# Two attention layers around a routed MLP: another order of the attention step, and GpSimd's normalisation ahead of the last tile's affine work

**Profile.** The page is one execution under the profiler, slowest core; times in us unless marked ns, Lnnn a source line. Parts: engine busy times, 40 slices in busy tenths (PEclk is TensorE's granted clock), DMA queues, the critical chain, the costliest instruction groups (busy, mean ns, idle before and its releaser), DMA issues.

```text
span 2341.6 us, 28869 instructions
## 1 busy us (share of the span) xinstructions
PE 2156.4 (92%) x10308; PEld 1800.7 (77%) x10308; DVE 1025.7 (44%) x1695; ACT 904.7 (39%) x1341; POOL 899.0 (38%) x761
## 2 busy tenths in 40 slices
PE   4799998999999999997899999999999985899995
PEld 3688887788888888886688888888888874678874
DVE  4688886432332332331222222222222125789885
ACT  3444534332222222231444444444444433354442
POOL 1222122510000000005465675675675652376685
PEclk8899999999999999998999999999999997899998
DMA  7122141520210201201343443443443432112211
GB/s 258 57 81 77 59 135 54 172 90 1 72 58 14 72 33 38 72 18 63 125 142 104 144 157 103 143 157 103 143 150 102 143 106 90 54 59 95 80 41 72
DMA packets 112708, 218.74 MB, mean 93 GB/s; under 512 B 36457, under 2 KB 36986, under 8 KB 112381
## 3 DMA queue, kind: packets, MB, share of 16 engines
q1 hardware_dynamic: 103452, 191.03, 24.9%
q0 software_dynamic: 9184, 26.76, 3.3%
HBM read 177.88 MB, written 39.88 MB: 93 GB/s over the span
## 4 chain that ended last, share of the span: by engine, by line
PE 74%; DVE 8%; POOL 6%; issue 5%; ACT 3%; DMA 2%; SPq 0%; POOLq 0%; DVEq 0%; ACTq 0%
PE bank L118 14%; PE bank L119 13%; PE bank L120 13%; PE pair L120 10%; PE pair L119 10%; PE pair L118 10%; POOL a_prob L470 1%; POOL order L1072 1%; POOL a_normed L505 1%; PE bank L818 1%; ACT x_tiles L549 1%; DVE a_top L644 1%; DMA ml_stage<-w_all 1%; PE pair L1329 1%; DVE a_mass L651 1%
## 5 line engine op out<-in xcount | busy, mean ns | idle before, releaser
L1288 DVE TENSOR_TENSOR ml_h<-pair,ml_h 128x512 fp32r<-128x512 f32 (+1 forms) x272 | 183.9, 676 | 1082.9 <-ACT pair L1170 1078.9
L1170 ACT ACTIVATE ml_h<-pair,ml_b 128x512 fp32r<-128x512 f32 (+1 forms) x272 | 184.0, 677 | 836.5 <-PE pair L120 832.3
L118 PE MATMUL bank<-ml_w,ml_h 128*128 128x512 f32 x1056 | 417.9, 396 | 33.8 <-DVE ml_h L1288 33.8
L120 PE MATMUL pair<-xt,ml_w 128*128 128x512 f32 (+1 forms) x1088 | 416.8, 383 | 0.0
L118 PE MATMUL pair<-xt,ml_w 128*128 128x512 f32 (+1 forms) x1088 | 416.8, 383 | 0.0
L119 PE MATMUL pair<-xt,ml_w 128*128 128x512 f32 (+1 forms) x1088 | 416.7, 383 | 0.0
L119 PE MATMUL bank<-ml_w,ml_h 128*128 128x512 f32 x1056 | 413.6, 392 | 0.0
L120 PE MATMUL bank<-ml_w,ml_h 128*128 128x512 f32 x1056 | 413.2, 391 | 0.0
L1065 POOL TENSOR_TENSOR ml_w<-ml_stage,ml_w 128x1024 fp32r<-128x1024 f32 x160 | 385.0, 2406 | 0.0
L118 PEld LDWEIGHTS bank<-ml_w,ml_h 128*128 128x128 f32 x1056 | 199.9, 189 | 76.9 <-DVE ml_h L1288 36.1
L118 PEld LDWEIGHTS pair<-xt,ml_w 128*128 128x128 f32 x1088 | 204.9, 188 | 40.7
(11 more groups left out here) (171 smaller groups left out, 3386.6 us busy)
## 6 DMA issues: line engine op xcount, KB each, us to landing
ml_stage<-w_all SPq DMA_DIRECT2D x160, 512.5 KB, 3.7
x_tiles<-x SPq DMA_DIRECT2D x24, 1024.0 KB, 5.7
a_res<-x SPq DMA_DIRECT2D x16, 1024.0 KB, 7.8
ml_other<-w_all SPq DMA_DIRECT2D x32, 256.5 KB, 5.9
ml_res<-x SPq DMA_DIRECT2D x8, 1024.0 KB, 5.6
x1s<-ml_res SPq DMA_DIRECT2D x8, 1024.0 KB, 4.3
x<-a_res SPq DMA_DIRECT2D x7, 1024.0 KB, 4.4
out<-a_res SPq DMA_DIRECT2D x7, 1024.0 KB, 4.5
```

Of the source, the lines that this page charges most:

```text
L118: pe.matmul(out, w[0], x[1], start=start, stop=False)
L120: return pe.matmul(out, w[1], x[0], start=False, stop=stop)
L1170: last = act.activation(dst, hid_bank[j % 2][:, 0:n], ACT.Relu, bias=b1[:, j:j + 1])
L1288: dve.tensor_tensor(h_hl[:, j % 2, 1, 0:n], hid_bank[j % 2][:, 0:n], h_hl[:, j % 2, 0, 0:n].bitcast(F32), ALU.subtract).then_inc(hid_ready, 1)
```

**Starting point.**

| what | before |
|---|---|
| time, median of 3 runs | 2345.39 us (2345.31 to 2346.07) |
| profiled execution | 2343.53 us, span 2341.6 us |
| PE busy over the span | 2156.4 us, 92% |
| DVE, ACT, POOL busy | 1025.7, 904.7, 899.0 us |
| 180 to 240 us (first layer): PE, DVE, POOL busy; clock | 58.61, 47.08, 13.74 us; 1.00 |
| 2120 to 2180 us (second layer): PE, DVE, POOL busy; clock | 56.93, 52.90, 37.72 us; 0.97 |
| 2180 to 2240 us (second layer): PE, DVE, POOL busy; clock | 53.94, 52.25, 46.68 us; 0.97 |

**Reference program.**

```python
def _layernorm(x, axis=-1, eps=1e-05):
    m = jnp.mean(x, axis=axis, keepdims=True)
    v = jnp.var(x, axis=axis, keepdims=True)
    return (x - m) / jnp.sqrt(v + eps)
...
    def _L1_xattn_ref(tgt, src, Wq, bq, Wk, bk, Wv, bv, Wo, bo):
        q = jnp.einsum('btd,hdk->bhtk', tgt, Wq) + bq[None, :, None, :]
        ...
        scores = jnp.einsum('bhtk,bhsk->bhts', q, k) * scale
        weights = jax.nn.softmax(scores, axis=-1)
        out = jnp.einsum('bhts,bhsk->bhtk', weights, v)
        ...
        return h @ Wo + bo
...
    x = x + jnp.tanh(g_xattn[0]) * _L0_xattn_ref(_layernorm(x, axis=-1), ctx_1024, ctx_1024, ...)
    x = x + jnp.tanh(g_ffn[0]) * _L0_ffn_ref(_layernorm(x, axis=-1), ...)
    x = x + jnp.tanh(g_xattn[1]) * _L1_xattn_ref(_layernorm(x, axis=-1), ctx_1024, ...)
    x = x + jnp.tanh(g_ffn[1]) * _L1_ffn_ref(_layernorm(x, axis=-1), ...)
```

**Modification.** The order of the step changes for both layers, and the tables that place scores, softmax, statistics and normalisation in it change with it; a use that a step lacks hands its work to the next one that is there (`placed`). The scores of the next tile are placed alike in both layers. In the second layer GpSimd does the four normalisations of the next tile's probabilities first and the scale, shift and sum of the last tile behind them; before, it did them the other way round. SyncE's part is untouched.

```diff
--- before.py
+++ after.py
@@ -1,5 +1,5 @@
 import math
-from collections import namedtuple
+from collections import defaultdict, namedtuple
 from contextlib import ExitStack
 
 import concourse.bass as bass
@@ -316,9 +316,9 @@
     res_loaded = [sem(f"{name}res_loaded{n}") for n in range(2)]
 
     QT, TURN, PV, XT, OUT = "qt", "turn", "pv", "xt", "out"
-    FULL_STEP = [(QT, 0), (QT, 1), (TURN, 0), (TURN, 1), (QT, 2), (TURN, 2), (TURN, 3), (PV, 0),
-                 (QT, 3), (TURN, 4), (TURN, 5), (PV, 1), (TURN, 6), (TURN, 7), (PV, 2),
-                 (XT, 0), (XT, 1), (PV, 3), (XT, 2), (XT, 3), (OUT, 0), (OUT, 1), (OUT, 2), (OUT, 3)]
+    FULL_STEP = [(QT, 0), (QT, 1), (QT, 2), (TURN, 0), (TURN, 1), (QT, 3), (TURN, 2), (TURN, 3), (PV, 0),
+                 (TURN, 4), (TURN, 5), (TURN, 6), (TURN, 7), (PV, 1), (PV, 2), (PV, 3), (XT, 0), (XT, 1),
+                 (OUT, 0), (XT, 2), (OUT, 1), (XT, 3), (OUT, 2), (OUT, 3)]
     NO_XT_STEP = [use for use in FULL_STEP if use[0] != XT]
     LAST_STEP = [use for use in NO_XT_STEP if use[0] != QT]
     OPENING = [(XT, i) for i in range(4)] + [(QT, i) for i in range(4)] + [(XT, i) for i in range(4)]
@@ -328,13 +328,30 @@
 
 
 
-    PRODUCED = {(TURN, 6): 0, (XT, 0): 1, (OUT, 0): 2, (OUT, 1): 3}
-    SCORES = {(PV, 2): 0, (PV, 3): 1, (OUT, 0): 2, (OUT, 2): 3}
-    EXPONENT = {(PV, 3): 0, (OUT, 0): 1, (OUT, 2): 2}
-    SUM = {(PV, 3): 0, (OUT, 0): 1, (OUT, 2): 2}
-    STATS = {(QT, 0): 0, (QT, 1): 1, (TURN, 1): 2, (QT, 2): 3}
-    NORM = {(TURN, 6): 0, (TURN, 7): 1, (PV, 2): 2, (XT, 0): 3}
-    LAST_NORM = {(TURN, 2): 0, (TURN, 3): 1, (PV, 0): 2, (TURN, 4): 3}
+    PRODUCED = {(TURN, 5): (0,), (PV, 2): (1,), (XT, 0): (2, 3)}
+    LAST_NORM = {(QT, 3): (0,), (PV, 0): (1,), (TURN, 5): (2,), (TURN, 6): (3,)}
+    if final:
+        SCORES = {(TURN, 5): (0,), (PV, 1): (1,), (XT, 0): (2,), (OUT, 1): (3,)}
+        EXPONENT = {(PV, 1): (0,), (XT, 1): (1,), (OUT, 2): (2,)}
+        SUM = {(PV, 2): (0,), (OUT, 1): (1,), (OUT, 2): (2, 3)}
+        STATS = {(QT, 0): (0,), (QT, 1): (1,), (TURN, 0): (2,), (TURN, 1): (3,)}
+        NORM = {(TURN, 6): (0,), (PV, 1): (1,), (PV, 3): (2,), (XT, 0): (3,)}
+    else:
+        SCORES = {(TURN, 5): (0,), (PV, 1): (1,), (XT, 0): (2,), (OUT, 2): (3,)}
+        EXPONENT = {(XT, 0): (0,), (XT, 1): (1,), (OUT, 2): (2,)}
+        SUM = {(XT, 0): (0,), (OUT, 0): (1,), (OUT, 1): (2,), (OUT, 3): (3,)}
+        STATS = {(QT, 0): (0, 1), (QT, 1): (2,), (QT, 2): (3,)}
+        NORM = {(TURN, 5): (0,), (TURN, 6): (1,), (PV, 3): (2, 3)}
+    MEAN, SHIFT = (TURN, 1), (TURN, 3)
+
+    def placed(table, plan):
+
+        found = defaultdict(tuple)
+        for use, groups in table.items():
+            at = FULL_STEP.index(use)
+            found[next(x for x in FULL_STEP[at:] if x in plan)] += groups
+        return found
+
     PEELED = 2
     LOOP_END = NT - 2
 
@@ -524,14 +541,14 @@
                 pool.tensor_tensor(res[:, s.par], res[:, s.par],
                                    rows[:, 0, :].unsqueeze(1).to_broadcast([P, SUB, D]),
                                    ALU.add).then_inc(res_biased, 1)
-                if s.has_last:
-                    last_norm_affine(s.u - 1)
-                    pool.wait_ge(f_scaled, 2 * s.u)
-                    pool.tensor_tensor(res[:, 1 - s.par], res[:, 1 - s.par], normed[:],
-                                       ALU.add).then_inc(out_ready, SUB)
             for i in range(SUB):
                 if s.has_v:
                     normalise(s.u + 1, 1 - s.par, i)
+            if final and s.has_last:
+                last_norm_affine(s.u - 1)
+                pool.wait_ge(f_scaled, 2 * s.u)
+                pool.tensor_tensor(res[:, 1 - s.par], res[:, 1 - s.par], normed[:],
+                                   ALU.add).then_inc(out_ready, SUB)
 
         steps(pool, opening, step)
         if final:
@@ -586,13 +603,16 @@
                 exponent(0, 0, i)
 
         def step(s):
+            exponents, last_norms = placed(EXPONENT, s.plan), placed(LAST_NORM, s.plan)
             for k, (kind, a) in enumerate(s.plan):
-                if s.has_v and (kind, a) in EXPONENT:
-                    exponent(s.u + 1, 1 - s.par, EXPONENT[kind, a])
-                if final and s.has_last and (kind, a) in LAST_NORM:
-                    last_norm(s.u - 1, 1 - s.par, LAST_NORM[kind, a])
-                if s.has_w and (kind, a) in NORM:
-                    norm(s.u + 2, s.par, [NORM[kind, a]])
+                for i in exponents[kind, a] if s.has_v else ():
+                    exponent(s.u + 1, 1 - s.par, i)
+                for i in last_norms[kind, a] if final and s.has_last else ():
+                    last_norm(s.u - 1, 1 - s.par, i)
+                if s.has_w:
+                    norm(s.u + 2, s.par, NORM.get((kind, a), ()))
+                if kind == TURN and a >= 4:
+                    act.wait_ge(full, s.after((PV, (a - 4) // 2)))
                 if kind != OUT:
                     hi_half(kind, a, s.use, k)
             if s.has_v:
@@ -727,26 +747,25 @@
 
         def step(s):
             v_par, hi = 1 - s.par, s.hi
+            shifts, sums = placed(SCORES, s.plan), placed(SUM, s.plan)
             for k, (kind, a) in enumerate(s.plan):
-                if s.has_v and (kind, a) in SCORES:
-                    softmax_shift(s.u + 1, v_par, s.pair + s.par, SCORES[kind, a])
+                for i in shifts[kind, a] if s.has_v else ():
+                    softmax_shift(s.u + 1, v_par, s.pair + s.par, i)
                 if kind == OUT:
                     residual(s, a, k)
                 else:
                     hi = hi + 1
                     lo_half(kind, a, k, hi)
-                if s.has_w and (kind, a) == (TURN, 5):
+                if s.has_w and (kind, a) == SHIFT:
                     norm_shift(s.u + 2)
-                if s.has_v and (kind, a) in SUM:
-                    softmax_sum(s.u + 1, v_par, SUM[kind, a])
-                if s.has_w and (kind, a) in STATS:
-                    group_stats(s.u + 2, s.par, s.pair + 2, STATS[kind, a])
-                if s.has_w and (kind, a) == (TURN, 3):
+                for i in sums[kind, a] if s.has_v else ():
+                    softmax_sum(s.u + 1, v_par, i)
+                for i in STATS.get((kind, a), ()) if s.has_w else ():
+                    group_stats(s.u + 2, s.par, s.pair + 2, i)
+                if s.has_w and (kind, a) == MEAN:
                     norm_mean(s.u + 2)
                 if final and kind == OUT and a > 0:
                     last_stats(s, a - 1)
-            if s.has_v:
-                softmax_sum(s.u + 1, v_par, SUB - 1)
             if final:
                 last_stats(s, SUB - 1)
                 last_mean(s)
@@ -799,15 +818,14 @@
                 scores(0, 0, i, i >= 2)
 
         def step(s):
+            produced = placed(PRODUCED, s.plan)
             for k, (kind, a) in enumerate(s.plan):
                 if (kind, a) == (QT, 0):
-
-                    pe.wait_ge(free, N_OPEN if isinstance(s.u, int) and s.u == 0 else s.use - 4)
-                before = PRODUCED if final and s.has_w else SCORES
-                if s.has_v and (kind, a) in before:
-                    if before[kind, a] == 0:
+                    pe.wait_ge(free, N_OPEN if isinstance(s.u, int) and s.u == 0 else s.use - 2)
+                for i in produced[kind, a] if s.has_v else ():
+                    if i == 0:
                         pe.wait_ge(free, s.after((QT, 3)))
-                    scores(s.u + 1, 1 - s.par, before[kind, a], True)
+                    scores(s.u + 1, 1 - s.par, i, True)
                 if (kind, a) == (TURN, 0):
                     pe.wait_ge(prob_ready, SUB * (s.u + 1))
                     if s.par == 0:
```

**After the run.** Change in run time: +4.1%.

| | before | after |
|---|---|---|
| time, median | 2345.73 us (2345.31 to 2347.07) | 2440.68 us (2440.3 to 2444.22) |
| span of the profiled execution | 2341.6 us | 2438.4 us |
| first attention: middle step / start of its last step | 40.7 us / 386.9 | 38.8 us / 371.1 |
| second attention: start of step 0 | 1999.2 | 1990.4 |
| start of step 1 | 2037.1 | 2023.3 |

The ratio is 1.0407, with a 95% interval of 1.0389 to 1.0425: 4% slower. A step starts where TensorE loads the weights of its first query product (in the last step, which has none, the first transpose of the probabilities). The changed kernel is 14.2 us ahead when step 2 of the second attention starts. Steps 2 to 5 then cost it 80.6 us (20.0 to 20.4 each), step 6 another 16.1, and the last step with the tail 14.2 us. In all 96.8 us of span.

A forecast was written before the change was run, and what follows sets the result against it. TensorE sets the pace, but in the second layer late x loads stop it. Sum: 2345 - 12 (first layer) - 5 (steps 0, 1) + 68 (steps 2 to 5) + 14 (step 6) + 15 (last step) = 2425 us, range 2390 to 2455.

The forecast's parts named there:

- Main cause: Second attention: GpSimd's moved scale, shift and sum (13.9 us) delay the store and the x load behind it; slower 0.93.
- The timing of the chain: Second-attention step: normalisation ends +4, sum +18, x load issued +23, landed +29; TensorE stops from +9 to about +30.
- The growth of a step: Second attention, steps 2 to 5: each step grows by some 17 us, together 68 us.
- Steps 0 and 1 of the second attention: First two steps of the second attention: together they give back about 5 us.
- The first attention: First layer: waits before x's first transpose go, a third query product precedes step 0's transposes; about 12 us saved.
- Step 6 and the end: Second attention: late values add 14 us in step 6; residual's buffer wait and GpSimd's scale add 15 in the last.
- The strongest other way: Both layers: with x's load not held behind the sum, TensorE only loses its waits; about 2320 us; faster 0.05.

**Why the prediction was right, and which of its terms were too small or too large.**

The prediction was 2425 us (2390 to 2455), the measured time 2440.68, against 2345.73 before.

**Main cause: shown.** In the second attention GpSimd now does its 13.7 us of scale, shift and sum for the last tile (9.18 and 4.49 us) behind the normalisation that ends 4.8 us into the step. SyncE issues in order, and it waits for that sum before it stores the tile; the next x tile and, in every second step, the values stand behind the store. x is used 28.8 us into the step; VectorE works in order and had stopped at its statistics for 23 us, so TensorE stopped for 20.8 us. With the move undone and all the rest of the change kept, the kernel took 2324.92 us, 116 us less than the changed one and 0.9% less than before; with only the move made in the old kernel it took 2469.71 us. The Trainium skill's page "PSUM — Partial Sum Buffer", section "Engine vs sequencer instructions", says that the queues of ScalarE, VectorE and GpSimd are strict FIFO. The trace agrees: VectorE's low half of the second query product, for which everything was ready 22.9 us earlier, starts only behind the first statistics of the late x tile.

**The timing of the chain: right, nearly to the microsecond.** I put the end of the normalisation at +4, the sum at +18, the load at +23, the data at +29 and TensorE's next matmul at about +30. The trace of step 3 has 4.8, 18.5, 23.3, 28.8 and 30.2, and 20.8 us of idling for the 21 predicted. In steps 2 and 4 the end is the same but the first stop is another, which I had only for step 6: the values, held in the same queue, stop TensorE for 16.9 and 16.4 us, and x for another 2.7 and 3.7.

**The growth of a step: mis-sized.** I took 17 us: 21 of idling and, by what is left of that sum, about 1 for half-speed matmuls, less 5 for the waits and the lowered clock of the old step. It measured 20.2 (63.2 against 43.05 us), which over four steps is 12.6 us, most of the miss. With the move undone and one small product of VectorE given to GpSimd, TensorE had no idle time, its clock was 1.00, and the same matmuls took 38.5 us a step. Against that, the old step lost 4.6 us (3.2 of idling, the rest slower matmuls), so the 5 was near. The changed step lost 24.7: 21.2 of idling, and 3.5 because TensorE was busy 42.0 us with the same matmuls, at a mean clock of 0.81 to 0.84. Those 3.5 are the term that I had too small.

The new order alone would not have given the 5 us back either. With the move undone a step took 42.3 us, 0.7 less than before. I had counted on the order to take away TensorE's wait in front of the first transpose of x; in the first attention it did, but in the second it exchanged it for another (9.0 us in four steps before, 9.3 after). Both waits stand behind one small operation of VectorE, the product of the mean and the inverse deviation. The new order places it at the start of GpSimd's bias sum, and there it takes 4.05 us (2.0 in the old order, 0.15 undisturbed). With that product moved to GpSimd as well, the step took 38.5 us and the kernel 2303.37 us, 1.8% less than before.

**Steps 0 and 1 of the second attention: right in size.** I let them give back 5 us. Step 0 gave back 5.0 (37.9 to 32.9 us) and step 1 only 0.4 (42.9 to 42.5); in step 1 the product took 4.03 us, and with the product moved to GpSimd and the move undone this step took 38.5.

**The first attention: right in kind, 3 us too large at the end.** I took about 12 us with the third query product ahead of the first transposes. Its step 0 fell from 35.0 to 30.1 us, its middle step from 40.7 to 38.8, and its last step started 15.8 us earlier; of this 8.8 were left when step 0 of the second attention started. Where the rest went was not followed up.

**Step 6 and the end: right within 2 us, with one of the causes not seen.** I took 14 us for step 6, where the values are late for the transposes. It grew by 16.1: SyncE began to issue the values 19.2 us into it, and TensorE idled 16.5 us in front of the transposes. I took 15 us for the last step, for a residual that waits for its buffer and for GpSimd's scale factors. It grew by 14.2 with the tail. The scale factors are there: ScalarE waited 15.1 us for those of tile 6, and TensorE 13.1 us behind it. The residual is not: GpSimd had added its bias 4.7 us before VectorE came to it, and VectorE waited there for TensorE's output product.

**The strongest other way, 2320 us if x were not held: wrong in its price.** With x and the values issued ahead of the wait for the sum, the kernel took 2384.38 us and a step 51.0. Behind the hold in SyncE's queue lies a second one: ScalarE waited 12.5 us for the scale factors, which GpSimd makes after the same sum, and TensorE 10.6 us behind it. Only with GpSimd's block itself put back did the time come near 2320 (2324.92). Of the 20.9 us that a step lost against that kernel, the loads are worth 12.2, and 8.7 stay with the scale factors. Both are net figures, since VectorE's product took 2.1 to 3.0 us in these steps of the changed kernel, 0.15 with the loads first and 4.05 with the block put back. No run made the scale factors early and left the loads late.

**What to carry to other kernels.**

When a block of work moves on an engine that is not the bottleneck, follow what its result releases: here a store, and in the same in-order DMA queue two loads that have nothing to do with it. Compute the new time of the last of them against the moment when its user, in order on its own engine, comes to it. Undo one part of a change at a time: this one held a gain of 0.9% in its order (1.8% with one small product moved as well) and a loss of 5% in one moved block.

**What the runs showed of the hardware.**

A VectorE operation of 128x4 elements with both inputs in SBUF took 4.05 us when it started half a microsecond into a GpSimd operation over SBUF (128x2048, 4.57 us), and ended with it. It took 2.95 us when it started 1.7 us into that operation and 2.0 us when it started 2.6 us into it, each time ending with it within 0.03 us, and 0.15 us when GpSimd had no such operation running. VectorE's operations that read one input from PSUM and one from SBUF ran beside such GpSimd operations in their usual 0.68 us. The Trainium skill's page "SBUF — State Buffer", section "SBUF: two separate sides", has the rule: an exclusive lock on a port pair that VectorE (in a two-port mode, or with two SBUF inputs while the GpSimd operation reads SBUF) and GpSimd share, held for the whole instruction. These rows agree with it. A small operation of VectorE can so take as long as what is left of GpSimd's large one, and the profile counts it as busy, not as waiting.
